# Weight product of round 2 in the fourth logits bank, and a logits half one slot earlier

## What was changed

`wh` writes into the fourth logits bank (`SIDE["wh"]`) and not into the ring of `ps_tp`, and moves from slot 11 to slot 8; `flip` moves from slot 8 to slot 6 and is copied into `xn` (`flip_t`). ScalarE's scaling of a pair's second tile (`sums_out`) goes from slot 4 to slot 3, in both rounds. In round 2 the first logits half goes from slot 9 to slot 10, the second from slot 13 to slot 12.

```diff
+        flip_t = xn[:, 0:2, :].rearrange("p k d -> p (k d)")
...
-        SIDE = {"norm": ps_lg[:, 0, 0:512], "out": ps_lg[:, 0, 512:CH], "flip": ps_lg[:, 1, 0:512]}
+        SIDE = {"norm": ps_lg[:, 0, 0:512], "out": ps_lg[:, 0, 512:CH], "flip": ps_lg[:, 1, 0:512],
+                "wh": ps_lg[:, 1, 512:CH]}
...
+            if g >= 3 and n == 1 and s == 6:
+                yield ("flip", G - 3, 0)
...
             if g >= 3 and n == 1 and s == 8:
-                yield ("flip", G - 3, 0)
-            if g >= 3 and n == 1 and s == 11:
                 yield ("wh", G - 3, 0)
...
                     act.wait_ge(side_full, side["norm", G - 1, 0] + 1)
+                    if G - 2 >= NP:
+                        act.wait_ge(side_full, side["wh", G - 2, 0] + 1)
...
             def flip_out(G):
                 act.wait_ge(side_full, side["flip", G, 0] + 1)
-                sc.copy(xn_t[:, 0:256], SIDE["flip"][:, 0:256]).then_inc(side_out, 1)
+                sc.copy(flip_t, SIDE["flip"][:, 0:256]).then_inc(side_out, 1)

             def wh_out(G):
-                use, f = ring["wh", G, 0], G % NP
-                bank = ps_tp[:, use % 2, 0:2 * D + 4].rearrange("p (j c) -> p j c", j=2)
-                act.wait_ge(tp_full, use + 1)
+                f = G % NP
+                bank = SIDE["wh"][:, 0:2 * D + 4].rearrange("p (j c) -> p j c", j=2)
+                act.wait_ge(side_full, side["wh", G, 0] + 1)
                 sc.copy(h2_new if f < NP - 1 else xa_nat[:, 2 * f:2 * f + 2, 0:D], bank[:, :, 0:D])
-                sc.copy(ends[:, 2 * f:2 * f + 2, :], bank[:, :, D:D + 2]).then_inc(tp_out, 1)
+                sc.copy(ends[:, 2 * f:2 * f + 2, :], bank[:, :, D:D + 2]).then_inc(side_out, 1)
...
-                        if s == 4 and 2 <= g < NP + 2:
+                        if s == 3 and 2 <= g < NP + 2:
                             sums_out(2 * (G - 2) + 1)
...
             def wh(G):
-                bank = free_bank(ring["wh", G, 0])
+                bank = side_bank("wh", G, 1, G % NP + 3)
                 pe.wait_ge(side_out, side["flip", G, 0] + 1)
...
-                        if g + 2 < NP and s == 9:
+                        if g + 2 < NP and s == 9 + n:
                             logits(n, g + 2, 0, 0)
-                        if g + 2 < NP and s == 13:
+                        if g + 2 < NP and s == 13 - n:
                             logits(n, g + 2, 0, 1)
```

More of the change, by code:

```diff
@@ L392, in store_wh @@
             def store_wh(f):
-                sp.wait_ge(tp_out, ring["wh", NP + f, 0] + 1)
+                sp.wait_ge(side_out, side["wh", NP + f, 0] + 1)
                 sp.dma_start(z_dram[0, f], h2_new).then_inc(wh_store, 16)
@@ L483, in _ @@
             sp.wait_ge(x2_store, 16 * NP)
-            sp.wait_ge(side_full, side["norm", 2 * NP - 1, 0] + 1)
+            sp.wait_ge(tp_full, ring["dst", 2 * NP - 1, 0] + 1)
             def load_x2(t):
@@ L1645, in wh @@
             def wh(G):
-                bank = free_bank(ring["wh", G, 0])
+                bank = side_bank("wh", G, 1, G % NP + 3)
                 pe.wait_ge(side_out, side["flip", G, 0] + 1)
                 for j in range(2):
-                    mm = t_.matmul(bank[:, (D + 2) * j:(D + 2) * j + D + 2], xn_t[:, P * j:P * j + P], gw_sb[:],
+                    mm = t_.matmul(bank[:, (D + 2) * j:(D + 2) * j + D + 2], flip_t[:, P * j:P * j + P], gw_sb[:],
                                    start=True, stop=True)
-                mm.then_inc(tp_full, 1)
+                mm.then_inc(side_full, 1)
             def dst(G):
@@ L1655, in dst @@
                 pe.wait_ge(wa_wide_ready, 1)
-                t_.matmul(bank[:, 0:256], wa_wide, xn_t[:, 0:256], start=True, stop=True).then_inc(tp_full, 1)
+                t_.matmul(bank[:, 0:256], wa_wide, flip_t, start=True, stop=True).then_inc(tp_full, 1)
             def q_rows(G):
```

## What the kernel has to compute

```python
for n in range(2):                        # the two rounds
    A = _top_p_attention(Xa, W1, W2, W3)  # softmax(q k^T), smallest entries dropped
    Xf = R @ Xf
    Xa = A @ Xa
    Z = Z + Xf @ U1[n].T + Xa @ U2[n].T
...
h = jnp.maximum(_layernorm(x, axis=-1), 0.0)
Wh = h @ W                                # the weight product that is moved
e = leaky_relu((Wh @ a[:d_out])[:, None] + (Wh @ a[d_out:])[None, :], 0.2)
h = softmax(where(mask, e, NEG_INF), axis=1) @ Wh
```

## The kernel as it stood

| quantity | value |
|---|---|
| time, median of 3 runs | 2511.77 us (2509.28 to 2511.9) |
| the profiled execution's own time | 2511.56 us |
| its span | 2509.8 us |
| mean granted TensorE clock | 0.918 of full speed |
| round 1, 140 to 950 us: TensorE, VectorE, ScalarE busy | 767.22, 676.43, 593.83 us of 810 |
| round 2, 1050 to 1990 us: TensorE, VectorE, ScalarE busy | 719.68, 826.04, 744.53 us of 940 |

### Profiler output for the unedited kernel

One profiled execution on the slowest core, in us unless ns is written; L12 is line 12 of the kernel. 1 busy time (PEld: TensorE's weight loads), 2 busy tenths in 40 slices (PEclk: granted clock), 3 DMA queues, 4 the chain that ended last, 5 costly groups with the idle time before them and its releaser, 6 DMA issues.

```text
span 2509.8 us, 44091 instructions
## 1 busy us (share of the span) xinstructions
PE 2014.0 (80%) x15407; PEld 1759.6 (70%) x15407; DVE 2078.4 (83%) x4074; ACT 1777.8 (71%) x2595; POOL 824.6 (33%) x1545
## 2 busy tenths in 40 slices
PE   6389999999999993588877786866588872999998
PEld 3168888888888981377766575755477872988888
DVE  5799999999889804988799888888988835999996
ACT  3867887788778527899877787877489522666665
POOL 3144344434434202546433352522354301111110
PEclk9589999999999996799988898988799885999999
DMA  3012222222222340022332333323133346544551
GB/s 96 4 54 92 97 95 93 93 97 95 93 92 93 99 145 4 22 75 89 79 77 46 73 79 79 79 60 78 40 80 92 77 92 208 196 180 179 190 195 53
DMA packets 77102, 235.87 MB, mean 94 GB/s; under 512 B 11424, under 2 KB 56352, under 8 KB 56352
## 3 DMA queue, kind: packets, MB, share of 16 engines
q1 hardware_dynamic: 76080, 232.50, 31.2%
q10 hardware_dynamic: 752, 0.16, 0.0%
HBM read 220.30 MB, written 12.34 MB: 93 GB/s over the span
## 4 chain that ended last, share of the span: by engine, by line
PE 30%; DVE 27%; ACT 14%; issue 12%; DVEq 9%; DMA 3%; ACTq 3%; POOLq 1%; SPq 0%; POOL 0%
PE ps_lg L1528 5%; PE ps_r L1588 4%; DVEq L1438 4%; PE ps_r L1603 4%; PE ps_tp L1578 4%; DVE cand L1182 4%; PE ps_a L1603 4%; DVE e_ring L1083 4%; DVE e_ring L1428 4%; PE ps_a L1588 3%; DVE w_buf L1175 3%; ACT unread L781 3%; ACT at_ring L853 2%; ACT e_ring L751 2%; DVEq L1244 2%
## 5 line engine op out<-in xcount | busy, mean ns | idle before, releaser
L853 ACT COPY at_ring<-ps_tp 128x512 f32<-128x512 f32 x512 | 290.7, 580 | 318.5 <-PE ps_tp L1578 314.3
L1528 PE MATMUL ps_lg<-k_t,q_cur 64*128 64x512 f32 x1024 | 298.4, 707 | 256.6 <-DVE e_ring L1083 216.0
L781 ACT ACTIVATE unread<-e_ring,minus,rate 128x4096 uint8<-128x4096 f32 x108 | 410.6, 3802 | 4.6
L1528 PEld LDWEIGHTS ps_lg<-k_t,q_cur 64*128 64x128 f32 x1024 | 101.4, 210 | 360.9 <-DVE e_ring L1083 224.2
L580 POOL TENSOR_SCALAR tgt<-zrow 128x1 f32<-128x1 f32 x64 | 162.9, 2545 | 554.0 <-ACT e_ring L751 435.4
L1182 DVE MAX8 cand<-w_buf 128x8 f32<-128x256 f32 x1024 | 339.9, 409 | 0.1
L1578 PE MATMUL ps_tp<-ident,e_ring 128*128 128x128 f32 x1728 | 273.9, 283 | 63.7 <-ACT at_ring L853 63.7
L1083 DVE TENSOR_SCALAR_CACHE_REDUCE e_ring<-ps_lg 128x2048 f32<-128x2048 f32 x108 | 247.5, 2291 | 82.5 <-PE ps_lg L1528 79.5
L1578 PEld LDWEIGHTS ps_tp<-ident,e_ring 128*128 128x128 f32 x1728 | 204.1, 145 | 133.2 <-ACT at_ring L853 76.4
L1175 DVE SCALAR_TENSOR_TENSOR w_buf<-e_ring,hi 128x4096 f32<-128x4096 f32 x54 | 242.1, 4482 | 37.4 <-ACT hi L844 30.3
L1301 DVE SCALAR_TENSOR_TENSOR e_ring<-e_ring,vst 128x4096 f32<-128x4096 f32 x43 | 191.3, 4482 | 20.8 <-issue 20.8
(11 more groups left out here) (361 smaller groups left out, 4843.4 us busy)
## 6 DMA issues: line engine op xcount, KB each, us to landing
adj_ring<-in_adjt SPq DMA_DIRECT2D x128, 1024.0 KB, 5.3
e_ring<-in_adj SPq DMA_DIRECT2D x16, 2048.0 KB, 8.4
adj_ring<-in_adj SPq DMA_DIRECT2D x16, 2048.0 KB, 8.2
q_cur<-q_scratch SPq DMA_DIRECT2D x64, 64.0 KB, 2.5
e_ring<-in_x SPq DMA_DIRECT2D x4, 512.0 KB, 6.7
z_scratch<-z_out SPq DMA_DIRECT2D x16, 128.0 KB, 2.0
k_t<-z_scratch SPq DMA_DIRECT2D x16, 128.0 KB, 2.1
k_t<-in_x SPq DMA_DIRECT2D x16, 128.0 KB, 2.2
```

Of the source, the lines that this page charges most:

```text
L781: sc.activation(unread[:], exps_of(T), (ACT.Relu, ACT.Sign)[kind], bias=minus1[:], scale=rate[:, k:k + 1], accum_out=sums[:, k, kind:kind ...
L853: sc.copy(at_ring[:, i % 4, :], ps_tp[:, use % 2, :]).then_inc(tp_out, 1)
L1528: mm = t_.matmul(ps_lg[:, u, 512 * c:512 * c + 512], q_cur[rows, g % 2, P * j:P * j + P], k_t[rows, col:col + 512], start=True, stop=True)
```

## Forecast, written ahead of the run

In round 2 VectorE was taken to be busy throughout settling pairs and to wait for the second logits half in keep pairs. 27.9 - 1.4 - 3 - 3, about 20 us off 2511.8, gave 2491 us, range 2482 to 2505.

## On the chip

Run time went down by 1.1%.

The changed kernel takes 2481.57 us (median of four runs, 2478.47 to 2482.49), the kernel before, run beside it, 2511.43 us. The ratio is 0.9887 with a 95% interval of 0.9875 to 0.9899: about 30 us, or 1.1%, off. The forecast was 2491 us, with 2482 as the low end of its range; the measured time lies 0.4 us under that end.

A forecast was written before the change was run, and what follows sets the result against it.

The forecast's parts named there:

- the pair that the forecast looked at: One round 2 pair where TensorE stands 3.55 us for a turn bank at slot 12 and VectorE idles 5.38 us.
- The half at slot 12: Round 2's second logits half, moved from slot 13, needs neither slot 12's turns nor its products; about 8 us earlier with the bank.
- The early waits: Two VectorE waits for logits early in round 2, before any weight product, expected to stay: 1.4 us.
- three transitions: Round 2 settling pairs followed by a keep pair that may start late on ScalarE: 1 us estimated for each.
- the border: In a few round 2 places VectorE may wait for this instead of the logits half; 3 us allowed.
- the give-back: What the forecast took off round 2's 27.9 us of waits: 1.4 us early waits, 3 us transitions, 3 us border.

## Looking back

### Why the prediction was right in its cause and short in its sum

The main cause of the measured outcome is that the weight product left the ring of two turn banks and came three slots sooner. VectorE then no longer waits for a pair's second logits half in round 2 (27.9 us in seven waits before, none after). That takes 26.0 us off the main part of round 2, counted from VectorE's 70th copy of a logits half (at 988 us) to its 128th and last. With that move kept and the half put back in slot 13, the kernel took 2483.83 us against 2481.57, and this part was the same to 0.01 us, apart from one stand of VectorE at a branch, which is counted by itself below.

- *TensorE stands 3.55 us for a turn bank that ScalarE empties only behind its probe, a row pass of 3.80 us; with the product out of that ring the half comes about 8 us sooner and VectorE's waits go whole.* Right. In the pair that the forecast looked at, the half started 8.90 us behind the probe's start before and 0.31 us ahead of it after. With the half put back in slot 13, TensorE's stand there was 0.87 us and not 3.55. The waits went whole, and the two early ones that the forecast kept (1.4 us) went too. The Trainium skill (Perfetto Trace Analysis, Identifying Performance Opportunities) says that the same gap repeating on the engine that should be saturated can mean too little PSUM for the next tile. This trace agrees: five gaps of 4.33 to 6.50 us on VectorE went once the product no longer took one of the two turn banks, though it came three slots sooner as well.
- *The half at slot 12 is part of it.* This failed as far as it goes beside the bank: it added nothing there. With it alone put into the kernel before, the time was 2494.9 us, and 14.2 of the 26.0 us were won. The five waits went, but in their places TensorE then stood 14.7 us for adjacency loads, and VectorE 12.2 us for the next half. The sync queue issues these loads right behind the small store that follows the late product, and they took 13.7 to 14.8 us to land, where the others took 5.0 to 8.0 us. With the product sooner, these waits aren't there. How much of the 26.0 us is the product's bank and how much its slot wasn't separated, and the first half's move to slot 10 was in every kernel that had the product moved.
- *The early waits stay (1.4 us), settling pairs give back 1 us for each of three transitions, and the border 3 us.* Too much. The border, the value that VectorE's selection takes from ScalarE's counts, was waited for 2.7 us longer, as allowed, but 1.9 us of this came behind the last logits copy and only 0.8 us in the 26.0 us. In the settling pairs a ScalarE pass did fall behind ScalarE's idle time (13.23 us there, 10.26 before), but nothing was given back: but for the one stand, no two logits copies in a row in this part lie more than 0.41 us further apart than before. Of the 27.9 us only 1.9 were lost (27.9 - 26.0) where the forecast took off 7.4 (1.4 + 3 + 3).
- *The change acts in round 2, and there by the waits for the half.* This failed: three terms were left out of the sum. Round 1 and the start of round 2 ended 3.4 us sooner. There the scaling at slot 3 removes 10.8 us of TensorE waits and adds 5.1 us of others, but the median with the scaling put back, 2483.53 us, doesn't tell its worth. The part behind the last logits copy won 7.8 us: the product three slots sooner is stored sooner, and VectorE's `rectify`, the end of the layer norm, waits for that store. With the product late in the last three iterations alone, its wait of 12.6 us returned, and 6.0 us of the 7.8 with it. And 8.1 us were lost at one branch of `settle`, where VectorE stood 12.42 us and not 4.35; with one store of 256 four-byte values moved off that branch, the stand was 4.55 us, and the kernel took 2473.88 us (0.9865 of the kernel before beside it, where the whole change has 0.9887).

The sum that the traces give is -3.4 - 26.0 + 8.1 - 7.8 = -29.1 us. The forecast had about 20; the terms that it left out come to -3.1 us together, and most of the rest is the give-back that it put too high. That left the time 0.4 us under its range.

### What to carry to other kernels

When a small side product shares a ring of buffers with the main stream, look at what its consumer does just before it empties the buffer: a 3.8 us pass there held the whole stream here. A buffer of its own, used at a time when it lies idle, freed the stream. When a step moves forward, follow its output too: the stores and loads behind it move with it, to their gain or onto something that is waiting. Before summing, list what the diff moves outside the stretch that it is about, here round 1 and the last iterations.

### What the runs showed of the hardware that was not expected

VectorE stood much longer at one branch when a small scattered store was in flight. At this branch of `settle` the stand was 4.20 to 4.55 us where no store of 256 four-byte values was issued at it, and 10.20 to 12.42 us in the four kernels where one was, up to 0.7 us behind the stand's start; moving that store alone brought it from 12.42 to 4.55 us. One packet of an instruction queue lies in that stand in the trace, with the store and without it; the profile doesn't say which engine's. It starts 2.4 to 2.7 us into the stand without the store and 4.2 to 5.1 us with it, and the stand goes on 1.3 to 1.4 us behind it without the store and 4.2 to 6.7 us with it. The Trainium skill (Runtime: NRT & Kernel Launch, Instruction fetch mechanics) says that a taken branch whose target isn't in the engine's window forces a DMA fetch before it can go on; the packet agrees with that. Why the stand grows by some 8 us is not shown. At the four settling branches before it in the changed kernel the same store goes out 0.35 to 1.42 us into the stand, and the stand stays at 2.0 to 2.3 us; no such packet starts within these four.

The same store goes with late loads. Right behind it (0.48 us) the 24 adjacency loads of 1 MB in two kernels took 13.7 to 15.6 us to land, the 91 others 5.0 to 8.0 us. With two such stores in a row, in the kernel that moved one, a load issued 8.2 us behind the second still took 13.1 us. That the store is what delays them wasn't tested by itself.

In round 1, traces of kernels with the same program there differ by up to 3.4 us (672.83 to 676.18 us for VectorE's copies 9 to 64), in steps of some 1.2 us at single pairs. A gain of 3 us in the median can't be read from one trace.
